# A graph network on one core: the last tiles of a block fetched row by row in layer 0 too, more of them in layers 1 and 2, and the stages between the layers rearranged

**Profiler page.** How to read it: one execution, slowest core, us unless ns; L and a number is a source line. 1 busy time by engine, 2 the same in 40 slices (tenths; PEclk the granted TensorE clock), 3 DMA queues, 4 the chain that set the end, 5 groups by cost and what they waited for, 6 DMA issues and landing times. The chain is left out here.

```text
span 18205.4 us, 309881 instructions
## 1 busy us (share of the span) xinstructions
PE 9751.6 (54%) x33299; PEld 7846.5 (43%) x33300; DVE 3706.6 (20%) x4254; ACT 2923.7 (16%) x13734; POOL 13099.2 (72%) x13775
## 2 busy tenths in 40 slices
PE   5443166665555555555556066665555555555554
PEld 2332055554444444444444055554444444444443
DVE  4225811111111111111112011111111111111113
ACT  2001111111111111111111111111111111111111
POOL 3773777777777777777774777777777777777774
PEclk8556555555555555555556555555555555555555
DMA  3223100000000000000002100000000000000001
GB/s 105 53 53 101 13 8 8 8 8 8 8 8 8 8 8 8 8 8 8 8 7 62 15 8 8 8 8 8 8 8 8 8 8 8 8 8 8 8 7 11
DMA packets 805736, 303.69 MB, mean 17 GB/s; under 512 B 504069, under 2 KB 773883, under 8 KB 803473
## 3 DMA queue, kind: packets, MB, share of 16 engines
q0 software_dynamic: 441536, 164.46, 8.2%
q1 hardware_dynamic: 314717, 126.79, 3.0%
q10 hardware_dynamic: 48198, 1.71, 0.1%
HBM read 207.94 MB, written 87.28 MB: 16 GB/s over the span
## 5 line engine op out<-in xcount | busy, mean ns | idle before, releaser
L127 POOL DMA_INDIRECT l_rows<-table,l_idx x12870 | 12229.0, 950 | 4395.0 <-issue 3925.7
L1182 PE MATMUL l_ps<-l_rows,l_hot 128*128 x28160 | 8329.4, 376 | 1008.5 <-issue 642.6
L1182 PEld LDWEIGHTS l_ps<-l_rows,l_hot 128*128 128x128 f32 x28160 | 7052.3, 311 | 2430.4 <-issue 1016.2
L1138 ACT ACTIVATE l_rows<-l_rows,all_big 128x16 f32<-128x16 f32 x13282 | 2679.6, 293 | 12964.4 <-issue 10885.4
L1179 PE MATMUL l_ps<-l_zero 1*128 1x128 bf16 x1760 | 457.4, 260 | 5937.8 <-issue 3402.2
L1210 DVE TENSOR_TENSOR all_big<-all_big,l_ps 128x128 f32 x1760 | 506.4, 288 | 13139.4 <-PE l_ps L1182 13139.4
L1179 PEld LDWEIGHTS l_ps<-l_zero 1*128 1x128 bf16 x1760 | 174.2, 99 | 6076.5 <-issue 3375.0
L1216 DVE TENSOR_TENSOR l_hot<-l_ps,all_local 128x1024 f32<-128x1024 f32 x1760 | 2125.6, 1218 | 50.4 <-issue 49.7
L127 POOL DMA_INDIRECT s_rows<-table,s_idx x832 | 785.0, 944 | 319.5 <-issue 253.2
L604 PE MATMUL s_ps<-s_zero 1*128 1x512 bf16 x224 | 100.9, 545 | 623.5 <-issue 573.7
L607 PEld LDWEIGHTS s_ps<-s_rows,s_hot 128*128 128x128 f32 x1792 | 379.4, 321 | 82.2 <-issue 82.0
(11 more groups left out here) (185 smaller groups left out, 1570.1 us busy)
## 6 DMA issues: line engine op xcount, KB each, us to landing
l_rows<-table SPq DMA_DIRECT2D x28840, 0.1 KB
l_rows<-table ACTq DMA_DIRECT2D x23896, 0.1 KB
l_rows<-table,l_idx POOLq DMA_INDIRECT x12870, 2.4
table<-midt_out SPq DMA_DIRECT2D x49, 512.0 KB, 3.3
table<-x1t_out SPq DMA_DIRECT2D x48, 512.0 KB
table<-ed_out SPq DMA_DIRECT2D x48, 320.0 KB
s_rows<-table,s_idx POOLq DMA_INDIRECT x832, 2.5
idx_d<-ed_typ SPq DMA_DIRECT2D x2, 3328.0 KB
```

Of the source, the lines that this page charges most:

```text
L127: pool.indirect_dma_start(out=out[:, j, :], out_offset=None, in_=table, in_offset=bass.IndirectOffsetOnAxis(ap=idx[:, j:j + 1], axis=0)).t ...
L1138: last = nc.scalar.activation(at, at, ACT.Copy, scale=env.big0[:, bass.ds((i * RING + b) * SPAN + j, 1)])
L1182: last = nc.tensor.matmul(sums[g % 2][:, bass.ds((v % GROUP) * FEAT, FEAT)], hot[:, g % 2, j, :], rows[:, bass.ds(v // GROUP, 1), :].rearr ...
```

**Timings so far.**

| | before |
|---|---|
| time, median of 3 | 18182.18 us (18149.1 to 18182.77) |
| the profiled execution's own time | 18207.2 us |
| span of its trace | 18205.4 us |
| GpSimd (POOL) busy | 13099.2 us, 72% |
| TensorE (PE) busy | 9751.6 us, 54% |
| VectorE (DVE) busy | 3706.6 us, 20% |
| ScalarE (ACT) busy | 2923.7 us, 16% |
| one-row DMAs issued by SyncE and by ScalarE | 28840 and 23896 |

**Computes.**

```python
x, src, dst = ...                    # 50000 x 16; 850000 edges, dst sorted
# layer 0: nodes in eights (6250 of 8 x 16), five types
msg = einsum('eoi,eib->eob', W[type6 - 1], xr[src])
x = layernorm(x + (segment_sum(msg + bias of the type, dst)))
# layers 1 and 2: 50000 nodes, eight relations
msg = x[src] @ W_r;  norm = 1 / max(count(dst, r), 1)
h = relu(segment_sum(msg * norm, dst) + x @ root1 + b1)
h = segment_sum((h[src] @ W2_r) * norm, dst) + h @ root2 + b2
out = layernorm(x + log_softmax(h))
```

**Change tried.**

- Layers 1 and 2: seven of the thirteen blocks of the ring now have three tiles by hand instead of two (33 tiles in 13 blocks instead of 26). SyncE takes 72 rows of each and ScalarE 56, where it was 70 and 58. The row addresses of a block are now one contiguous list, loaded 32 at a time across the tiles, where each tile had its own list.
- Layer 0: the last of the 32 tiles of a block is fetched by hand, 64 rows by SyncE and 64 by ScalarE.
- Layer 0 starts GpSimd when the first quarter of the buffer has been cleared. x and the weights of layer 1 are loaded during it, x straight into the accumulator.
- Stage x1 takes its layer norm in seven sets of seven node tiles, interleaved with the making of the table, where it was done whole before the table.
- The root terms and biases of layers 1 and 2 go into the accumulator ahead of the sum instead of being added behind it; ReLU goes into ScalarE's copy in the middle stage.
- The first stage: TensorE's product for the window bounds comes behind two table tiles instead of eight, ScalarE issues the table's stores in place of SyncE, and the second index list is turned among the destination lists instead of behind them.

```diff
 GATES = 220
 
 PARTS = 8
-EARLY = 8
+EARLY = 2
+IDX1_AFTER = 5
 TPW = 7
 SETS = WINS0 // TPW
 CHUNK = TPW * CH
 
 LAST_UNIT = FULL_TILES + 1 - (TILES - UNIT)
-HAND = 2
-BY_HAND = [2] * RING
-SP_ROWS = 70
+HAND = 3
+BY_HAND = [3 if b % 2 == 0 else 2 for b in range(RING)]
+SP_ROWS = 72
 ACT_ROWS = P - SP_ROWS
 LOADED = 32
...
                                 in_offset=bass.IndirectOffsetOnAxis(ap=idx[:, j:j + 1], axis=0)).then_inc(landed, 16)
 
 
-def fetch_rows(eng, nc, out, table, numbers, landed):
-    count = numbers.shape[1]
-    for n in range(0, count, LOADED):
-        z = min(n + LOADED, count)
+def fetch_rows(eng, nc, cells, table, numbers, landed, size=FEAT * 4):
+    for n in range(0, len(cells), LOADED):
+        z = min(n + LOADED, len(cells))
         _, nums = nc.values_load_multi_w_load_instructions(numbers[:, n:z], engines=[eng.engine])
-        for j, v in enumerate(nums):
-            eng.dma_start(out[n + j:n + j + 1, :].bitcast(U8),
-                          table[bass.ds(v, FEAT * 4)].rearrange("(a f) -> a f", a=1)).then_inc(landed, 16)
+        for cell, v in zip(cells[n:z], nums):
+            eng.dma_start(cell.bitcast(U8), table[bass.ds(v, size)].rearrange("(a f) -> a f", a=1)
+                          ).then_inc(landed, 16)
+
...
             load_list(sp, typ8, env.type8, type8_in)
 
-            for t in range(WINS0):
-                rows = TAIL0 if t == WINS0 - 1 else P
-                sp.wait_ge(read_out, t + 1)
-                sp.dma_start(table0[t * P:t * P + rows, :], out[0:rows, t % 2, :]).then_inc(stored[t % 2], 16)
-
             sp.wait_ge(tables_ready, 1)
             for to, frm in ((env.step_d, step_v), (env.step0_d, step_v0)):
                 sp.dma_start(to.rearrange("(p j) -> p j", j=SPAN), frm[0:SPANS, :]).then_inc(tables_out, 16)
...
@@ -311,6 +314,9 @@
                     act.wait_ge(stored[t % 2], 16 * (t // 2))
                 nc.scalar.copy(out[:, t % 2, 0:512], mul_ps[t % 2][:, 0, :])
                 nc.scalar.copy(out[:, t % 2, 512:width], mul_ps[t % 2][:, 1, 0:width - 512]).then_inc(read_out, 1)
+                act.wait_ge(read_out, t + 1)
+                rows = TAIL0 if t == WINS0 - 1 else P
+                act.dma_start(table0[t * P:t * P + rows, :], out[0:rows, t % 2, :]).then_inc(stored[t % 2], 16)
 
             def turned_lists(to, done, a, z):
                 view = to[:, :].rearrange("q (p k) -> q k p", k=PER)
...
             turned_lists(typ6, 0, 6, batches)
-            for b in range(3, PARTS):
+            act.wait_ge(wide_read, batches)
+            last0 = typ6[:, :].rearrange("p (b t) -> p b t", t=SPAN0)[:, :, SPAN0 - 1]
+            nc.scalar.activation(hand0, last0, ACT.Copy, scale=float(ROW0 * 4)).then_inc(hand0_ready, 1)
+            for b in range(3, IDX1_AFTER):
                 local_slots(b)
             act.wait_ge(idx1_ready, 1)
-            turned_lists(typ8, batches, 0, batches)
+            for b in range(IDX1_AFTER, PARTS):
+                a = (b - IDX1_AFTER) * 5
+                turned_lists(typ8, batches, a, min(a + 5, batches))
+                local_slots(b)
             act.wait_ge(wide_read, 2 * batches)
             last = typ8[:, :].rearrange("p (b t) -> p b t", t=SPAN)[:, :, SPAN - HAND:]
             nc.scalar.activation(hand[:, :, :], last, ACT.Copy, scale=float(FEAT * 4)).then_inc(hand_ready, 1)
...
             for b in range(PARTS):
+                if b == IDX1_AFTER:
+                    dve.wait_ge(wide_turned, batches)
+                    dve.wait_ge(type8_in, 48)
+                    st(nc.vector.scalar_tensor_tensor(flat[:, :], src[:, :], float(RELS), typ8[:, :],
+                                                      ALU.mult, ALU.add))
+                    st.wait()
+                    dve.sem_inc(idx1_ready, 1)
                 dve.wait_ge(got_in[b], 16 * part)
...
@@ -557,37 +581,57 @@
 
         @block.sync
...
+
...
                 sp.dma_start(idx[:, b, :], env.idx0_d[:, bass.ds(k * SPAN0, SPAN0)]).then_inc(idx_in[b], 16)
+                for to, a in ((env.sp_nums0, 0), (env.act_nums0, half)):
+                    sp.dma_start(to[:, b, :], env.hand0_d[a:a + half, bass.ds(k, 1)].rearrange("e a -> a e")
+                                 ).then_inc(nums_in[b], 16)
+                sp.wait_ge(start, b + 1)
+                sp.sem_inc(sp_claimed, 1)
+                sp.wait_ge(nums_in[b], (turn + 1) * 32)
+                sp.sem_inc(sp_claimed, 1)
+                fetch_rows(sp, nc, [rows[e:e + 1, (b + 1) * SPAN0 - 1, :] for e in range(half)], table_bytes,
+                           env.sp_nums0[:, b, :], sp_rows[b], ROW0 * 4)
             each_block(sp, env.gate_t, NODES0, TILE_ROUNDS, body)
 
         @block.gpsimd
         def _(pool):
-            pool.wait_ge(start, 1)
-
             def body(b, turn, k):
+                pool.wait_ge(start, b + 1)
                 pool.wait_ge(idx_in[b], (turn + 1) * 16)
                 pool.sem_inc(claimed, 1)
                 for u in range(UNITS0):
                     at = b * SPAN0 + u * UNIT
-                    fetch(pool, rows[:, at:at + UNIT], env.table0, idx[:, b, u * UNIT:(u + 1) * UNIT], UNIT,
-                          landed[b][u])
+                    fetch(pool, rows[:, at:at + UNIT], env.table0, idx[:, b, u * UNIT:(u + 1) * UNIT],
+                          UNIT - 1 if u == UNITS0 - 1 else UNIT, landed[b][u])
             each_block(pool, env.gate_t, NODES0, TILE_ROUNDS, body)
 
         @block.scalar
         def _(act):
+            weights.load(act)
+            act.wait_ge(zeroed, 1)
+            load_x(act, env, env.acc0, x_in)
+
             def body(b, turn, k):
+                act.wait_ge(nums_in[b], (turn + 1) * 32)
+                act.sem_inc(act_claimed, 1)
+                fetch_rows(act, nc, [rows[e:e + 1, (b + 1) * SPAN0 - 1, :] for e in range(half, P)], table_bytes,
+                           env.act_nums0[:, b, :], act_rows[b], ROW0 * 4)
                 for u in range(UNITS0):
-                    act.wait_ge(landed[b][u], (turn + 1) * (16 * UNIT))
+                    act.wait_ge(landed[b][u], (turn + 1) * (16 * (UNIT - 1 if u == UNITS0 - 1 else UNIT)))
+                    if u == UNITS0 - 1:
+                        act.wait_ge(sp_rows[b], (turn + 1) * (16 * half))
+                        act.wait_ge(act_rows[b], (turn + 1) * (16 * half))
                     act.sem_inc(arrived, 1)
             each_block(act, env.gate_t, NODES0, TILE_ROUNDS, body)
             act.sem_inc(arrived, BLOCKS0 * UNITS0)
...
@@ -613,16 +656,19 @@
 
         @block.vector
         def _(dve):
+            for b in range(RING0):
+                nc.vector.memset(rows[:, b * SPAN0:(b + 1) * SPAN0, :], 0.0).then_inc(start, 1)
             nc.vector.memset(zero[:, :], 0.0)
-            nc.vector.memset(env.acc0[:, :, :], 0.0)
-            nc.vector.tensor_copy(iota_ps[:, 0:P], env.lane_id[:, :])
-            nc.vector.memset(rows[:, :, :], 0.0).then_inc(start, 1)
-            dve.wait_ge(start, 1)
+            nc.vector.memset(env.acc0[:, WINS0 - 1:, :], 0.0).then_inc(zeroed, 1)
+            nc.vector.tensor_copy(iota_ps[:, 0:P], env.lane_id[:, :]).then_inc(start, 1)
+            dve.wait_ge(start, RING0 + 1)
+            weights.make_mix(dve)
+            dve.wait_ge(x_in, 32)
             dve.sem_inc(added, 2)
...
+        self.width = CH * RELS * FEAT
+        self.weights_in, self.mix_step = s.sem("weights_in"), s.sem("mix_step")
+
+    def load(self, eng):
         for i in range(CH):
             eng.dma_start(self.rep[i * FEAT:(i + 1) * FEAT, 0:RELS * FEAT].rearrange("b (r c) -> b r c", c=FEAT),
                           self.w.rearrange("r b c -> b r c")).then_inc(self.weights_in, 16)
             eng.dma_start(self.rep[i * FEAT:(i + 1) * FEAT, RELS * FEAT:], self.root).then_inc(self.weights_in, 16)
+        eng.dma_start(self.bias_row, self.bias.rearrange("(a c) -> a c", a=1).to_broadcast([P, FEAT])
+                      ).then_inc(self.weights_in, 16)
 
     def make_mix(self, dve):
         nc, st = self.nc, Steps(dve, self.mix_step)
...
+                                 ).then_inc(self.back, 1)
         turn_back(0)
         for t in range(WINS0):
...
-            nc.vector.tensor_copy(to, self.mul_ps[t % 2][:, 2, 0:ROW0]).then_inc(self.read_rest, 1)
+        dve.wait_ge(self.multiplied, t + 1)
+        if t > 1:
+            dve.wait_ge(self.stored[t % 2], (t // 2) * self.per_tile())
+        nc.vector.tensor_copy(self.out[:, t % 2, 512:1024], self.mul_ps[t % 2][:, 1, :])
+        to = self.out[:, t % 2, 1024:] if self.root_d is not None else self.values[:, t, :]
+        nc.vector.tensor_tensor(to.rearrange("n (o c) -> n o c", c=FEAT),
+                                self.mul_ps[t % 2][:, 2, 0:ROW0].rearrange("n (o c) -> n o c", c=FEAT),
+                                self.bias, ALU.add).then_inc(self.read_rest, 1)
 
     def per_tile(self):
         return 16 if self.root_d is None else 32
 
-    def sp(self, sp):
```

(199 more changed lines are left out.)

67 lines of the change are left out of this document (39 added, 28 removed).

**Estimate beforehand.** GpSimd was taken to set the pace, one gather every 1.25 us, with SyncE just keeping up. Savings of 170 + 20 + 53 + 30 + 40 = 313 us gave 17870 us, range 17780 to 18010 us.

**Outcome.** The kernel now needs 1.5% less time.

The changed kernel takes 17905.05 us (median of 4, 17898.66 to 17915.66) against 18181.3 us before: a ratio of 0.9853, 95% interval 0.9836 to 0.987. The profiled execution took 17915.66 us, its span 17913.9 us. The timings of the kernel before fall into two groups, 18146 to 18152 us and 18180 to 18206 us over all sessions, so a saving is known to some 50 us only.

The account below looks back on a forecast made before the run.

Parts of the forecast that it names:

- 170 us for both: Layers 0, 1 and 2: 136 gathers taken from GpSimd, 110 in layers 1 and 2 and 26 in layer 0, 1.25 us each.
- two lengths of gap behind 32 rows: SyncE's register loads: 2.3 us in a block's first tile, 6.9 us in its second, whose list is loaded in smaller steps.
- 87 us for a block with three tiles and 59 us for one with two: SyncE in layers 1 and 2, all gaps short: 74 us a block on average against GpSimd's 77, so SyncE just keeps up.
- the failure that it guarded against: SyncE: long gaps come with row count, some 86 us a block, about 19500 us; slower by over 0.2% had chance 0.18.
- 143 us for them: Shorter stages outside the gathers: 20 us layer 0's start, 53 us stage x1, 30 us first stage, 40 us passes and weights.
- the head of the stage that falls away: Stage x1: of 65 us spent before its first table tile, some 53 us go.
- Root, bias, ReLU and weights: Root, bias and ReLU passes and the middle stage's weights: 40 us saved.
- First stage and start of layer 0: 30 us from the first stage, and 20 us because GpSimd's layer 0 start no longer waits for a 13.7 us clear.

**Why the prediction was right, and where its terms were off.**

The prediction had said 17870 us, in 17780 to 18010 us, and 17905.05 us was measured; the saving forecast was 313 us, the one measured 276 us. With the same instructions and one list 16 bytes further on, in a later session, the kernel took 17870.64 us and saved 332 us. That the one time is the forecast to the microsecond is luck: the gathers came as forecast, and two terms of the stages missed in opposite directions.

**The cause of the gain.** GpSimd's gathers set the pace of the layers, and 136 of them were given to other engines. Seven more tiles in thirteen blocks of layers 1 and 2, the largest part, were worth 135.7 us: without them the kernel took 18006.35 us, and with them, at the same pace of the gathers, 17870.64 us. Layer 0's 26 gathers show as 32 us in the traces at that pace (1037.3 to 1005.2 us). The prediction had 170 us for both, 1.25 us each; traces of the changed instructions give between 132 and 168 us. The low end is the changed kernel's own trace, where every gather, also those of layer 0, took 1.2515 us instead of 1.2486 us. That costs 13,500 x 0.0029 = 39 us over the kernel, and it is about the miss of the predicted time. The same instructions ran at 1.2487 us in another execution, so neither the third tile nor the rows slow the gathers.

**The condition of the gain.** SyncE issues one DMA a row and loads the rows' addresses into registers 32 at a time. It had 69 us of work in a block of 77.5 us before. The prediction read two lengths of gap behind 32 rows, 2.3 us in a block's first tile and 6.9 us in its second, held that they come from where the list of addresses begins, and forecast 87 us for a block with three tiles and 59 us for one with two. Measured are 88 and 60 us, 75 us on average against GpSimd's 77. With the list moved 8 bytes, and every instruction the same, the median load took 6.7 us instead of 2.1 and all gaps of 32 were 6.9 us, the blocks took 119 and 83 us and the kernel 22884.32 us; moved 16 bytes, the load took 2.1 us and the kernel 17870.64 us. So the place of the list decides, not the number of rows. The prediction had priced long gaps at 86 us a block and 19500 us (by its own figures, 9 us more than GpSimd needs in each of 208 blocks, 19700 us); with every gap long it is 103 us a block and 22884.32 us, so the failure that it guarded against was undersized. The old layout began the second tile's list 280 bytes behind the first (232 bytes for ScalarE), which leaves 8 over 16; lists of 72 and 56 numbers, joined, never do. The Trainium skill, "Advanced Engine Details and Errata", section "SBUF Cachelines", says that SBUF has lines of 16 bytes, and that accesses which each go to a different line pay a penalty. The traces agree with it in so far as 16 bytes change nothing and 8 do (2.1 and 6.7 us a load). The runs do not show how a load reads its list.

**The stages between.** The prediction had 143 us for them, and 160 us came between the two traces (49.8 + 25.0 + 50.2 + 34.6). Two of its terms were mis-sized, and a third came in another place than it said.

- Stage x1, which makes layer 1's table: it had counted 53 us, the head of the stage that falls away. The head did shrink, by 58 us, from 71 us ahead of the first table store to 13. But VectorE makes both the norm and a part of every tile, and the 49 tiles went from 2.2 to 2.8 us each, which takes 29 us back. With 3 us more ahead of the stage, the stretch is 25 us shorter, and 29 to 36 us in the four other traces with these instructions. With the norm put back ahead of the tiles they took 2.2 us each again.
- Root, bias, ReLU and weights: it had 40 us, and the two stretches behind layers 1 and 2 became 85 us shorter. Half of that was a part of the change that the prediction did not speak of. The numbers that TensorE loads now carry bounds, so it has two register instructions ahead of each product instead of four, and a group of eight products takes about 5.3 us instead of 7.7. What is left for it behind the last gather fell from 48 to 26.5 us in both layers. That part alone made the kernel before 43 us quicker (18202.84 to 18159.93 us). Taken out of the changed kernel it cost 112 us, 67 at the ends of the two layers and 43 in one wait of GpSimd for a buffer. The remaining 42 us are, by subtraction, the passes and the weights, as forecast.
- First stage and start of layer 0: 50 us forecast, 49.8 us between the traces, but not where the text put 30 of them. The last gather of destinations is issued at 306.8 us before and 306.6 us after. Their first starts 37 us earlier, and then they wait 85 us instead of 56 us for TensorE, which is still busy with the table. All the gain lies behind them, where 67 us to the first gather of layer 0 became 18 us.

The last of these terms is also the least certain. The first stage of the kernel before took 374.1 us in one execution and, with the same instructions, 317.8 us in another, where TensorE's products for the table took 520 ns each instead of 785. The changed kernel's takes 320 to 324 us, with products of 762 to 786 ns in all six traces of it. So this part of the change gains 50 us over the longer kind of execution and nothing over the shorter. What makes the two kinds, and why no trace of the changed kernel has the shorter products, stays open. The 56 us between them are also the 56 us between the savings of 332 and 276 us; with the quick first stage and the slower gathers (35 us, 17905.05 against 17870.64) the kernel before would take about 18203 - 56 + 35 = 18182 us, and 18181.3 us was timed beside the changed kernel. This fits, but no trace of that session's kernel before was kept, so it is not shown.

The shorter groups of TensorE and the passes that are gone show in VectorE's timeline behind the last gather (17778.60 us after, 18035.54 us before), first after, then before:

```profile
17800.17 0.29 DVE L1292 TENSOR_TENSOR all_big<-all_big,l_ps 128x128 f32 x1 [4.36 <-PE l_ps L1260]
17805.14 0.29 DVE L1292 TENSOR_TENSOR all_big<-all_big,l_ps 128x128 f32 x1 [4.68 <-PE l_ps L1260]
17807.15 1.08 DVE L1377 TENSOR_REDUCE end_stat<-all_big 128x56 f32<-128x896 f32 x1 [1.72 <-PEq L110]
```

```profile
18076.14 0.29 DVE L1210 TENSOR_TENSOR all_big<-all_big,l_ps 128x128 f32 x1 [6.61 <-PE l_ps L1182]
18083.49 0.29 DVE L1210 TENSOR_TENSOR all_big<-all_big,l_ps 128x128 f32 x1 [7.07 <-PE l_ps L1182]
18083.70 6.68 DVE L1225 TENSOR_TENSOR all_big<-all_big,l_bias_in 128x6272 f32<-128x6272 f32 x1
18090.42 6.69 DVE L1230 TENSOR_TENSOR all_big<-all_big 128x6272 f32<-128x6272 f32 x1
```

The last adds are 5.0 us apart after and 7.4 us before, and the two passes of 6.7 us are gone.

**What to carry to other kernels.**

Before work is moved to an engine that looks idle, its queue is to be read gap by gap: SyncE showed no busy time at all and was 90% full, and whether it could take on a third tile in every other block hung on 8 bytes in the place of a list. Numbers that are loaded into registers in bulk are best begun at a multiple of 16 bytes, and so is every piece of the list; here 0 and 16 bytes were quick and 8 were not. Where stages are interleaved on one engine, what falls away at the head is to be set against what each tile then takes. Bounds on loaded numbers are worth a look wherever TensorE's products wait for register instructions. And a saving is to be read against more than one trace of the kernel before: here one stage of it had two lengths, 56 us apart.
